# Half of the keys' probabilities transposed by DMA instead of TensorE, in a masked attention layer

**Profiler page.** How to read it: one execution, slowest core, us unless ns; L and a number is a source line. 1 busy time by engine, 2 the same in 40 slices (tenths; PEclk the granted TensorE clock), 3 DMA queues, 4 the chain that set the end, 5 groups by cost and what they waited for, 6 DMA issues and landing times. The chain is left out here.

```text
span 693.3 us, 21788 instructions
## 1 busy us (share of the span) xinstructions
PE 671.4 (97%) x7394; PEld 528.2 (76%) x7394; DVE 663.2 (96%) x1604; ACT 635.6 (92%) x1013; POOL 507.7 (73%) x230
## 2 busy tenths in 40 slices
PE   6889899999999999999999999999999999999994
PEld 4558687777877777787778778777777878777774
DVE  5789899999999999999999999999999999999995
ACT  4379899999999999999999999999999999999994
POOL 0484787777887777789877777897777779877412
PEclk9999999999999999999999999999999999999998
DMA  9939433222333331223333222333332223330000
GB/s 278 271 123 249 173 123 127 82 64 105 125 125 125 125 123 50 94 108 125 125 125 125 89 67 94 125 125 125 125 124 70 71 110 125 125 125 4 4 6 12
DMA packets 19316, 77.86 MB, mean 112 GB/s; under 512 B 2016, under 2 KB 14560, under 8 KB 15072
## 3 DMA queue, kind: packets, MB, share of 16 engines
q1 hardware_dynamic: 19296, 77.60, 32.7%
HBM read 69.73 MB, written 2.10 MB: 104 GB/s over the span
## 5 line engine op out<-in xcount | busy, mean ns | idle before, releaser
L315 POOL TENSOR_SCALAR mask<-adj_in 128x1024 bf16<-128x1024 int32 (+1 forms) x93 | 444.7, 4781 | 86.7 <-DVE maxes L501 62.4
L501 DVE CUSTOM_DVE_ANT_0 rows<-ps,mask 128x512 f32<-128x512 f32 x512 | 339.7, 680 | 11.6 <-PE ps L669 9.4
L392 ACT ACTIVATE rows<-rows,shift,exp_scale 128x1024 f32<-128x1024 f32 x256 | 318.1, 1243 | 2.1
L518 DVE TENSOR_TENSOR p_lo<-ps,p_hi 128x1024 f16<-128x1024 f32 x256 | 311.8, 1218 | 1.7 <-ACT p_hi L399 1.7
L678 PEld LDWEIGHTS ps<-ident,rows 128*128 128x128 f32 x2048 | 229.1, 140 | 65.4 <-DVE p_lo L518 50.2
L399 ACT CAST p_hi<-ps 128x1024 f16<-128x1024 f32 x254 | 255.0, 1004 | 23.4 <-PE ps L678 21.7
L678 PE MATMUL ps<-ident,rows 128*128 128x128 f32 x2048 | 267.3, 274 | 1.9 <-DVE p_lo L518 1.5
L692 PE MATMUL ps<-v_split,p_hi 128*128 128x128 f16 x2048 | 241.6, 220 | 1.1 <-DVE p_lo L518 1.0
L694 PE MATMUL ps<-v_split,p_lo 128*128 128x64 f16 x2048 | 228.3, 193 | 0.0
L692 PEld LDWEIGHTS ps<-v_split,p_hi 128*128 128x128 f16 x2048 | 186.6, 98 | 33.9 <-DVE p_lo L518 1.1
L694 PEld LDWEIGHTS ps<-v_split,p_lo 128*128 128x128 f16 x2048 | 180.1, 98 | 31.8
(11 more groups left out here) (58 smaller groups left out, 241.3 us busy)
## 6 DMA issues: line engine op xcount, KB each, us to landing
adj_in<-in_adj_dram SPq DMA_DIRECT2D x32, 2048.0 KB, 7.7
x_rows<-in_x_dram SPq DMA_DIRECT2D x4, 512.0 KB, 5.8
out_dram<-normed SPq DMA_DIRECT2D x32, 64.0 KB, 1.6
q_hi<-x_cols SPq DMA_DIRECT2D x4, 448.0 KB, 7.4
q_lo<-x_cols SPq DMA_DIRECT2D x4, 448.0 KB, 9.4
k_split<-p_hi SPq DMA_DIRECT2D x4, 128.0 KB, 4.9
k_split<-p_lo SPq DMA_DIRECT2D x4, 128.0 KB, 4.8
k_split<-p_hi SPq DMA_DIRECT2D x1, 512.0 KB, 10.3
```

What stands on the lines that cost most here:

```text
L315: nc.gpsimd.tensor_scalar(mask[:, par, c], adj_in[:, par, c], 0.0, MASKED, ALU.is_le, ALU.mult)\
L392: nc.scalar.activation(rows[:, h, c], rows[:, h, c], ACT.Exp, bias=shift[:, h:h + 1], scale=exp_scale[:, :], accum_out=sums[:, tile_par, h ...
L501: nc.vector.tensor_tensor_reduce(out=rows[:, h, c], in0=ps[:, SCORE + slot, :], in1=mask[:, tile_par, c], scale=1.0, scalar=2 * MASKED, op ...
L518: nc.vector.tensor_tensor(p_lo[:, s % 4, :], turned_probs(s), p_hi[:, s % 4, :], ALU.subtract)\
```

**Old kernel.**

- Time, median of 3 runs: 696.12 us (693.76 to 697.28)
- Span of the profiled execution: 693.3 us
- TensorE (PE) busy: 671.4 us, 97%
- VectorE (DVE) busy: 663.2 us, 96%
- ScalarE (ACT) busy: 635.6 us, 92%
- GpSimd (POOL) busy: 507.7 us, 73%
- Moved by DMA: 77.86 MB, mean 112 GB/s

**Computes.**

```python
q = (x @ Wq).reshape(N, HEADS, DH)          # N = 4096, HEADS = 2, DH = 64
k = (x @ Wk).reshape(N, HEADS, DH)
v = (x @ Wv).reshape(N, HEADS, DV)
scores = jnp.einsum('nhd,mhd->hnm', q * SCALE, k)
scores = jnp.where(adj[None, :, :] > 0, scores, NEG_INF)
attn = jax.nn.softmax(scores, axis=-1)
sat = jnp.einsum('hnm,mhd->nhd', attn, v).reshape(N, V_DIM)
out = jnp.concatenate([sat[:SIZE_U] @ weightr, sat[SIZE_U:] @ weightd], axis=0)
out = jax.nn.leaky_relu(out + bias, negative_slope=0.01)
x = _layernorm(x + out, axis=-1)
```

**Change tried.** In every unit the first 2048 keys (`TURN_COLS`) go as before. For the other 2048 (`SEND_COLS`) GpSimd makes the float16 upper part `d_hi` and the lower part `d_lo` from `rows` in SBUF, and two DMAs with transpose from SyncE's queue write `dt_hi` and `dt_lo`, which TensorE multiplies by v one unit later. The adjacency is loaded by a DMA from GpSimd's queue that casts int32 to bfloat16 straight into `mask`, and VectorE turns it into the mask in place, in two halves a tile. The exponentials are taken in two instructions of 2048 keys instead of four of 1024. VectorE now writes the negative scaled scores and takes their minimum; `shift_of` moves from ScalarE to VectorE. The layer norm's last step moves from ScalarE to VectorE, the leaky activation from VectorE to ScalarE and GpSimd; the bias and the sum of the two summands of v are added by TensorE. Transposes on TensorE run one step ahead instead of two.

```diff
+        d_hi = sb("d_hi", [P, HEADS, HALF], F16)
+        d_lo = sb("d_lo", [P, HEADS, HALF], F16)
+        dt_hi = sb("dt_hi", [P, HEADS, HBLOCKS, P], F16)
+        dt_lo = sb("dt_lo", [P, HEADS, HBLOCKS, P], F16)
...
+            def send(unit, h, tile):
+                wait_apart(sp, attended_send, unit - 1)
+                wait_apart(sp, send_hi_ready, unit + 1)
+                sp.dma_start_transpose(out=dt_hi[:, h, :, :], in_=d_hi[:, h, :]).then_inc(hi_sent[h], 16)
+                wait_apart(sp, send_lo_ready, unit + 1)
+                sp.dma_start_transpose(out=dt_lo[:, h, :, :], in_=d_lo[:, h, :]).then_inc(lo_sent[h], 16)
...
+            def load_adj(t, par):
+                wait_apart(pool, scores_taken, 2 * CH * (t - 1))
+                pool.dma_start(mask[:, par, :], adj_tiles[:, t, :]).then_inc(adj_loaded[par], 16)
+            def upper_send(unit, h, tile):
+                wait_apart(pool, probs_send, unit + 1)
+                wait_apart(pool, hi_sent[h], 16 * tile)
+                nc.gpsimd.tensor_copy(d_hi[:, h, :], rows[:, h, SEND_COLS]).then_inc(send_hi_ready, 1)
+            def lower_send(unit, h, tile):
+                wait_apart(pool, lo_sent[h], 16 * tile)
+                wait_apart(pool, send_hi_ready, unit + 1)
+                nc.gpsimd.tensor_tensor(d_lo[:, h, :], rows[:, h, SEND_COLS], d_hi[:, h, :], ALU.subtract)\
+                  .then_inc(send_lo_ready, 1)
...
-            def make_mask(t, q, par, part, steps):
-                if part == 0:
-                    if not isinstance(t, int) or t >= 2:
-                        wait_apart(pool, scores_taken, 2 * CH * (t - 1))
-                    wait_apart(pool, adj_loaded[par], 16 * (q + 1))
-                c = slice(part * WIDTH, (part + steps) * WIDTH)
-                nc.gpsimd.tensor_scalar(mask[:, par, c], adj_in[:, par, c], 0.0, MASKED, ALU.is_le, ALU.mult)\
-                  .then_inc(masked, steps)
...
+                for k, h, r, unit, tile, end in slots(p, last):
+                    if h == 0:
+                        if not first:
+                            leaky(tile - 2)
+                            add_x(tile - 2, r)
+                        if not last:
+                            load_adj(tile + 2, r)
+                    else:
+                        sum_up(tile, r)
+                        if not first:
+                            inverse_deviation(tile - 2, r)
+                    if not (last and k == 3):
+                        upper_send(unit + 1, 1 - h, tile + h)
+                        lower_send(unit + 1, 1 - h, tile + h)
...
+            def exps(unit, h, par, part):
+                act.wait_ge(shifts_ready, unit + 1)
+                c, done = ((TURN_COLS, probs_turn), (SEND_COLS, probs_send))[part]
+                nc.scalar.activation(rows[:, h, c], rows[:, h, c], ACT.Exp, bias=shift[:, h:h + 1], scale=-1.0,
+                                     accum_out=sums[:, par, h, part:part + 1]).then_inc(done, 1)
...
+            def mask_half(q, par, part):
+                if part == 0:
+                    wait_apart(dve, adj_loaded[par], 16 * (q + 1))
+                c = slice(part * HALF, (part + 1) * HALF)
+                nc.vector.tensor_scalar(mask[:, par, c], mask[:, par, c], 0.0, MASKED, ALU.is_le, ALU.mult)\
+                  .then_inc(masked, 1)
...
+                        dve.wait_ge(turned, 2 * before + j // STEP + 1)
+                    elif j == CH // 2:
+                        dve.wait_ge(send_lo_ready, before + 1)
                 wait_apart(dve, scored, g + 1)
                 c = slice(j * CHUNK, (j + 1) * CHUNK)
-                nc.vector.tensor_tensor_reduce(out=rows[:, h, c], in0=ps[:, SCORE + slot, :], in1=mask[:, tile_par, c],
-                                               scale=1.0, scalar=2 * MASKED, op0=ALU.add, op1=ALU.max,
-                                               accum_out=maxes[:, h, j:j + 1]).then_inc(scores_taken, 1)
-            def top_of(unit, h):
-                dve.wait_ge(scores_taken, CH * (unit + 1))
-                nc.vector.tensor_reduce(top[:, h:h + 1], maxes[:, h, :], AX.X, ALU.max).then_inc(tops_ready, 1)
...
+                nc.vector.tensor_tensor_reduce(out=rows[:, h, c], in0=ps[:, SCORE + j % 2, :], in1=mask[:, tile_par, c],
+                                               scale=neg_scale[:, :], scalar=FARTHEST, op0=ALU.add, op1=ALU.min,
+                                               accum_out=nearest[:, h, j:j + 1]).then_inc(scores_taken, 1)
+            def shift_of(unit, h):
+                wait_apart(dve, scores_taken, CH * (unit + 1))
+                nc.vector.tensor_tensor_reduce(out=lifted[:, :], in0=nearest[:, h, :], in1=lifts[:, :], scale=1.0,
+                                               scalar=FARTHEST, op0=ALU.add, op1=ALU.min,
+                                               accum_out=shift[:, h:h + 1]).then_inc(shifts_ready, 1)
...
+                nc.vector.tensor_scalar(normed[:, par, :], resid[:, par, :], moments[:, par, 0:1], rstd[:, par:par + 1],
+                                        ALU.subtract, ALU.mult).then_inc(normed_ready, 1)
...
+                for k, h, r, unit, tile, end in slots(p, last):
+                    g = CH * unit + AHEAD
+                    lower_turn(2 * unit, 2 * k)
+                    if h == 1:
                         invert_sums(tile, r)
-                    if not (last and k >= 2):
-                        mask_max(STEP * n + AHEAD + 1, h, tile + 1, 1 - r, STEP * i + 1, 1, n)
-                    if h == 1 and i == 2 and not (first and r == 0):
-                        leaky(tile - 1)
+                    if not end:
+                        for j in range(CH // 2):
+                            mask_near(g + j, h, tile + 1, 1 - r, j, unit)
+                    lower_turn(2 * unit + 1, 2 * k + 1)
+                    if h == 1 and not last:
+                        mask_half(p + 1, r, 0)
+                    if not end:
+                        for j in range(CH // 2, CH // 2 + STEP):
+                            mask_near(g + j, h, tile + 1, 1 - r, j, unit)
                     if not first:
-                        if h == 0 and i == 1:
+                        if h == 0:
                             statistics(tile - 2, r)
-                        if h == 0 and i == 2:
                             mean_variance(tile - 2, r)
-                        if h == 0 and i == 3:
                             add_eps(tile - 2, r)
-                        if h == 1 and i == 2:
-                            offset_of(tile - 2, r)
+                        else:
+                            normalise(tile - 2, r, p - 1)
+                    if not end:
+                        for j in range(CH // 2 + STEP, CH):
+                            mask_near(g + j, h, tile + 1, 1 - r, j, unit)
+                    if h == 1 and not last:
+                        mask_half(p + 1, r, 1)
+                    if not end:
+                        shift_of(unit + 2, h)
...
+            def attend_sent(unit, h, tile, half):
+                if half == 0:
+                    pe.wait_ge(hi_sent[h], 16 * (tile + 1))
+                    pe.wait_ge(lo_sent[h], 16 * (tile + 1))
+                for b in range(half * HBLOCKS // 2, (half + 1) * HBLOCKS // 2):
+                    last = weigh(h, HBLOCKS + b, dt_hi[:, h, b, :], dt_lo[:, h, b, :], False, b == HBLOCKS - 1)
+                if half == 1:
+                    last.then_inc(attended_send, 1)
...
+                    ahead(0)
+                    turn(2 * unit + 1, 2 * k + 1, unit, h)
+                    ahead(1)
+                    sent(0)
+                    if h == 1 and not (first and k == 1):
+                        project_sat(tile - 1)
+                    ahead(2)
+                    ahead(3)
+                    sent(1)
+                    ahead(4)
+                    ahead(5)
+                    attend_turned(2 * unit, 2 * k, unit, tile, h)
+                    ahead(6)
+                    if not (last and k == 3):
+                        turn(2 * unit + 2, 2 * k + 2, unit + 1, 1 - h)
+                    ahead(7)
+                    if h == 0 and not (first and k == 0):
                         turn_sat(tile - 1)
-                    if not (last and k >= 2):
-                        score(STEP * n + AHEAD + 1, h, tile + 1, STEP * i + 1, 1)
-                    attend(n, s, unit, tile, h, 1)
-                    if h == 0 and i == 3 and not (isinstance(p, int) and p == 0 and k == 0):
-                        project_sat(tile - 1)
+                    attend_turned(2 * unit + 1, 2 * k + 1, unit, tile, h)
```

More of the change, by code:

```diff
@@ L61, in gnn_layer @@
     PAIRS = TILES // 2
+    UNITS = HEADS * TILES
     CH = N // CHUNK
-    STEPS = CH // STEP
     WIDTH = STEP * CHUNK
-    PAIR_STEPS = 4 * STEPS
+    HALF = N // 2
+    HBLOCKS = HALF // P
+    TURNS = HALF // WIDTH
     AHEAD = 2 * CH
-    TURN_AHEAD = 2
-    assert D == P and HEADS * DH == P and STEPS == 4
```

(172 more changed lines are left out.)

203 lines of the change are left out of this document (58 added, 145 removed).

**Effect.** The edit cost 18.7% of the run time.

The changed kernel takes 825.04 us (median of 4 runs, 822.06 to 827.93) against 695.34 us (693.76 to 697.28) for the kernel before on the same chip: 1.187 times as long, 95% interval 1.182 to 1.191, or 130 us more. The span of the profiled execution is 825.5 us. Two of the five runs of the kernel with the subtraction in four pieces, shown further down, took over 1.5% more than its fastest (767.72 and 776.09 us) and are left out of its time and ratio.

A forecast was written before the change was run, and what follows sets the result against it. GpSimd was taken as the bound at 10.6 us a unit: 64 x 10.6 = 678 us, plus 53 us of start and end, plus some 15 us more, gave 746 us, 8 times in 10 between 645 and 860 us.

The forecast's parts named there:

- GpSimd becomes the bound: In each unit GpSimd's copy, subtraction, small operations, DMA issue and handing over to VectorE take 10.4 to 10.8 us, setting the pace.
- The copy and the subtraction: GpSimd's two new operations on 2048 elements a unit: subtraction about 4.7 us, copy perhaps 3.7 us.
- The row of the integer mask pass: Profile row for GpSimd's mask pass in the kernel before, read as 3.38 us per 1024 elements plus 0.17 us.
- the rival: GpSimd's 4 us instruction blocks VectorE's two-port modes, 2 us a unit: VectorE's 9 us become 11, 772 us; no separate chance.
- VectorE 8.5 to 9 us a unit: VectorE's work in the loop after losing two lower parts (2.4 us) and gaining half a mask (0.7 to 1.2 us).
- TensorE about 8 us: TensorE's work a unit in the loop once half of its transposes are gone: about 8 us.
- 4 us and hidden: The two transposing DMAs carry 1 MB a unit, taking 4 us at the adjacency load's rate, hidden behind other work.
- Some 15 us of later start and longer end: Outside the loop, masks delay the start and GpSimd and DMA in series lengthen the end: some 15 us beside 53 us.

**Why the prediction missed.**

The forecast was 746 us, 51 us more than before, with GpSimd setting the pace. The measured time is 825.04 us, 130 us more, and GpSimd does not set the pace.

The main cause of the 130 us: VectorE now has an instruction that does not run while GpSimd's subtraction does, the in-place bfloat16 mask, and one half of each mask stands where GpSimd is in the middle of that subtraction of 4.08 us. Once a tile it was held, and took 2.7 to 3.7 us instead of 0.68. Three runs show it. With the same instructions and only the held one moved to where GpSimd is idle, the kernel fell from 825.04 to 729.37 us. A reduction of the same length in the old place, which leaves the masking out, was never held and gave 719.26 us. The subtraction cut into four shorter instructions, with VectorE's program unchanged, gave 756.19 us.

The Trainium skill, "SBUF — State Buffer", section "SBUF: two separate sides", says that a VectorE instruction in a two-port mode and a GpSimd instruction exclude each other for a whole instruction. The traces agree, in both directions: a mask issued 1.4 us into a subtraction ended 0.55 us after the subtraction did, and a 128 wide GpSimd addition behind the mask took 0.91 us instead of 0.45.

Point by point:

- "GpSimd becomes the bound", at 10.6 us a unit (one head of a tile). This step failed. The copy and the subtraction were put at 3.7 and 4.7 us and take 1.89 and 4.08, and with all its small operations GpSimd is busy 7.3 us a unit (465.7 / 64), 56% of the span; it waits 171 us for exponentials. The copy's 3.7 us came from no row; the subtraction was put at 2.2 ns an element, and its pieces of 512 and the whole of 2048 (1.16 and 4.08 us) make that 1.9. The row of the integer mask pass was also misread: 7.09 us less 3.63 us is 3.46 us for 1024 elements, not 3.38, but no stated term of the sum uses it. That the kernel became slower, as forecast, owes nothing to this step.
- The block between the two engines was named only as a rival, at 2 us a unit and 772 us in all, and was kept out of the sum. It is what happened. The holds themselves are 76 us (119.5 us of masks less 64 x 0.68), 1.2 us a unit, less than the rival said; its total still fell 53 us short.
- What the rival lacked is what the pause sets off, and VectorE's other work costs more than the 9 us that it started from (below). TensorE idles, its granted clock falls (to 0.51 for 6 us in one tile, 0.91 in the mean), and VectorE waits for scores. A tile takes 23.9 us, and 20.5 us with the mask moved, 3.4 us less. The mask's wait is 2.5 us of that, a new wait of the layer norm's last step takes 1.0 back, so about 1.9 us a tile is left for the low clock. That share is an estimate from this subtraction. It fits the mean clock of 0.91, which is some 4.3 us a tile at the lower level, but no run held the clock up with the block in place.
- "VectorE 8.5 to 9 us a unit" and "TensorE about 8 us". With no mask held, the loop still takes 10.0 to 10.2 us a unit, what the kernel before needed. From 240 to 600 us of the kernel before, TensorE was busy for all 360.0 us and VectorE for 357.3; with the mask moved TensorE was busy for 317.7 us of that stretch and VectorE for 334.6, which is 9.0 and 9.5 us a unit. Three things are known of why removing 2.4 us of lower parts a unit bought nothing. The pass over the scores takes 0.67 us from start to start instead of 0.60, because its scale is now read from SBUF: with a constant in its place it was 0.61 us. The layer norm's last step is held 1 us a tile. And TensorE and VectorE wait for each other over two score banks, which is argued from the waits and was not tried. Removing the first gave 0.36 us a tile and removing the second 0.2, so neither alone sets the loop.
- "4 us and hidden" for the two transposing DMAs of a unit: hidden is right in the loop. TensorE waited for them once, 9.6 us, at the start. Each landed 4.3 to 4.4 us after its issue, so 4 us for the two together was too little, and the DMA engines are busy 73% of the time over the loop, against 30% before.
- "Some 15 us of later start and longer end", 68 us in all beside the loop. The changed kernel has 61 us beside its 32 tiles (825.5 less 32 x 23.89), against 54 before (693.3 less 32 x 19.97), so the forecast was 7 us too high; 9.6 of the 61 us are one wait of TensorE for transposed data. With the mask moved it is 73 us (728.2 less 32 x 20.47), and 17 us of it is one stop of all engines near 80 us, behind the transposes and the transfers of q that stand together in SyncE's queue. The reason given, a later start because of the masks, is not what these stops show.

So of the 130 us nearly all is the loop, 3.9 us a tile. Moving the one mask half took some 110 us off the loop and cost 12 at the start and end; the median fell by 96. The other 34 us are, in that kernel, a start and end 19 us longer and a loop 0.5 us a tile slower than before.

**What to carry to other kernels.**

When work goes to GpSimd, look at which of VectorE's instructions no longer run beside it, and place those where GpSimd waits for its input anyway; where it can't be avoided, cut GpSimd's instruction into pieces. Such a hold-up is written down as busy time of the held instruction, so look for one group whose longest instruction is several times its median. And a standstill can cost more than its own length: here TensorE's 3 us a tile were followed by a lower granted clock, and the estimate above puts that at nearly 2 us more.

**What the runs showed of the hardware.**

- GpSimd turned 2048 float32 into float16 in 1.89 us and subtracted 2048 in 4.08 us; 512 took 1.16 us. Its integer compare and multiply had taken 3.63 us for 1024 in the kernel before.
- A DMA with transpose of 128 x 2048 float16, SBUF to SBUF, landed in 4.3 to 4.4 us (medians), and the casting load of a 2 MB tile of int32 to bfloat16 in 8.3 us, against 7.7 us for the plain load in the kernel before.
- One exponential of 2048 elements took 1998 ns; two of 1024 took 1243 ns each in the kernel before, so I estimate the fixed part at 0.49 us.
- A scale read for each partition made VectorE's pass over 512 scores in PSUM 60 ns longer (744 against 684 ns).
- VectorE's 128 wide float32 `tensor_scalar` with two operands from SBUF was held like the bfloat16 one, 1.30 us against 0.35; a `tensor_reduce` over bfloat16, 0.68 us beneath the same subtraction, was not.
